# Moving the zero fill of a DRAM scratch tensor behind the last stack that the attention front writes

**Trace summary.** One profiled execution on the slowest core, in us unless ns is written; L12 is line 12 of the kernel. 1 busy time (PEld: TensorE's weight loads), 2 busy tenths in 40 slices (PEclk: granted clock), 3 DMA queues, 4 the chain that ended last, 5 costly groups with the idle time before them and its releaser, 6 DMA issues.

```text
span 319.3 us, 6876 instructions
## 1 busy us (share of the span) xinstructions
PE 246.8 (77%) x1769; PEld 166.3 (52%) x1769; DVE 188.8 (59%) x627; ACT 126.3 (40%) x290; POOL 135.2 (42%) x372
## 2 busy tenths in 40 slices
PE   0095711599999999999999999720599999999981
PEld 0084600366666666766666675410256565666561
DVE  6959993355556576666657664343066655566650
ACT  2077610344444445445445544320044433334330
POOL 1543430001102654446265446655216556555662
PEclk9999975555555555555555555555599999999998
DMA  6696899055433464533546402501202211121000
GB/s 187 205 291 199 191 345 249 8 169 97 119 101 60 160 136 168 128 90 124 97 165 133 165 35 87 179 1 66 83 20 57 71 50 50 52 67 45 22 4 0
DMA packets 32439, 35.74 MB, mean 112 GB/s; under 512 B 2835, under 2 KB 27284, under 8 KB 32416
## 3 DMA queue, kind: packets, MB, share of 16 engines
q1 hardware_dynamic: 30096, 30.92, 35.9%
q0 software_dynamic: 1504, 3.17, 3.1%
q10 hardware_dynamic: 816, 1.39, 1.6%
HBM read 22.77 MB, written 12.95 MB: 112 GB/s over the span
## 4 chain that ended last, share of the span: by engine, by line
PE 65%; DVE 10%; issue 10%; POOL 5%; DMA 4%; ACT 2%; DVEq 1%; POOLq 1%; ACTq 0%; SPq 0%
PE bank L962 14%; PE bank L849 10%; PE bank L829 9%; PE bank L840 8%; PE bank L972 6%; PE bank L857 5%; PE bank L980 3%; PE bank L927 3%; DMA qk_stacked<-b_sb 2%; PE bank L918 2%; PE bank L910 2%; PE bank L877 1%; ACT attT L577 1%; DVE w_sb L655 1%; DVE rowmax L663 1%
## 5 line engine op out<-in xcount | busy, mean ns | idle before, releaser
L663 DVE TENSOR_REDUCE rowmax<-bank 128x4 f32<-128x512 f32 x64 | 43.6, 686 | 20.6 <-PE bank L829 20.6
L556 ACT ACTIVATE probsT<-bank 128x512 f32<-128x512 f32 x64 | 38.1, 597 | 41.2 <-PE bank L840 40.3
L962 PE MATMUL bank<-w_sb,gotT 128*128 x92 | 46.5, 629 | 5.9 <-issue 4.5
L840 PE MATMUL bank<-qk 51*128 51x128 bf16 x256 | 39.5, 309 | 10.4 <-DMA qk<-maxT 10.4
L829 PE MATMUL bank<-qk 48*128 48x128 bf16 x256 | 38.6, 304 | 5.0 <-DVE rowmax L663 4.4
L849 PE MATMUL bank<-probsT,vpad 128*32 128x128 f32 x512 | 42.1, 421 | 0.0
L774 DVE TENSOR_TENSOR gate<-bank,b_sb 128x512 f32<-128x512 f32 x23 | 15.9, 692 | 40.6 <-PE bank L962 40.6
L840 PEld LDWEIGHTS bank<-qk 51*128 51x128 bf16 x256 | 27.3, 141 | 14.4 <-DMA qk<-maxT 10.7
L829 PEld LDWEIGHTS bank<-qk 48*128 48x128 bf16 x256 | 25.3, 135 | 15.9 <-issue 11.0
L509 POOL TENSOR_TENSOR base<-got,b_sb 128x128 f32<-128x128 f32 x23 | 17.0, 738 | 36.8 <-DVE final L782 36.1
L470 POOL TENSOR_TENSOR var<-mv,eps 128x1 f32<-128x1 f32 x16 | 3.1, 192 | 68.0 <-DVE mv L693 67.9
(11 more groups left out here) (174 smaller groups left out, 475.3 us busy)
## 6 DMA issues: line engine op xcount, KB each, us to landing
qk<-qk_stacked SPq DMA_DIRECT2D x16, 384.0 KB, 6.6
b_sb<-b SPq DMA_DIRECT2D x9, 512.0 KB, 5.5
w_sb<-w SPq DMA_DIRECT2D x8, 512.0 KB, 3.5
qk_stacked<-w_sb SPq DMA_DIRECT2D x4, 768.0 KB, 7.9
qk_stacked<-b_sb SPq DMA_DIRECT2D x4, 768.0 KB, 7.7
tile_rows<-empty SPq DMA_DIRECT2D x1, 2967.0 KB, 11.8
got<-tile_rows SPq DMA_DIRECT2D x23, 129.0 KB, 2.1
w_sb<-w SPq DMA_DIRECT2D x8, 256.0 KB, 3.7
```

The source lines that it names most:

```text
L556: a.activation(probsT[f][:, :], bank[2 + f % 2][:, :], ACT.Exp, scale=float(HD) ** -0.5).then_inc(probs_ok, 1)
L663: v.tensor_reduce(rowmax[w][:, 4 * f:4 * f + 4], bank[f % 2][:, :].rearrange("t (j k) -> t j k", j=4), X, ALU.max).then_inc(max_ok, 1)
L840: last = t.matmul(bank[2 + f % 2][:, j * S:(j + 1) * S], this_qk[lo:lo + DEPTH, 1, i, :], this_qk[lo:lo + DEPTH, 0, i, :], start=True, sto ...
L962: last = t.matmul(bank[2 * u + k][:, :], gotT[u][:, :], w1_sb[:, bass.ds(e * (2 * F) + k * F, F)], start=True, stop=True)
```

**Timings so far.**

| | us |
|---|---|
| median of 3 runs | 320.7 (320.58 to 321.95) |
| the profiled execution's own time | 321.76 |
| its span in the profile | 319.3 |

**Computes.**

```python
x = x + xattn(_layernorm(x), ctx_1024, ctx_1024, Wq, bq, Wk, bk, Wv, bv, Wo, bo)   # 16 heads, head width 8
x = x + ffn(_layernorm(x), router_w, router_b, w1, b1, w2, b2)

# inside xattn
scores = jnp.einsum('bhqd,bhkd->bhqk', qh, kh) / jnp.sqrt(jnp.float32(Hd))
attn = jax.nn.softmax(scores, axis=-1)
out = jnp.einsum('bhqk,bhkd->bhqd', attn, vh)

# inside ffn
logits = jnp.einsum('bsd,de->bse', x, router_w) + router_b
top1 = jnp.argmax(jax.nn.softmax(logits, axis=-1), axis=-1)
for i in range(E):
    h = jnp.einsum('bsd,df->bsf', x, w1[i]) + b1[i]
    a, g = jnp.split(h, 2, axis=-1)
    y = jnp.einsum('bsh,hd->bsd', a * jax.nn.sigmoid(g), w2[i]) + b2[i]
    out = out + jnp.where((top1 == i)[..., None], y, 0.0)
```

**Change tried.** The zero fill is no longer issued ahead of the first stack write, but right behind the write of the last pair's stack and ahead of SyncE's wait for the stack writes. GpSimd no longer waits for it ahead of all slots, but in the sixth slot, ahead of the first scatter.

```diff
             sp.wait_ge(consts, 1)
             sp.wait_ge(in_ctx, 16)
-            sp.dma_start(tiles_dram.rearrange("(j s) w -> s j w", s=S),
-                         empty[:, :].unsqueeze(1).to_broadcast([S, TILES, WIDTH])).then_inc(tiles_empty, 16)
             for u in range(2):
                 write_parts(u, u, 0, first_out)
             sp.wait_ge(first_out, 32)
@@
             load_qk(1, 1)
             write_parts(PAIRS - 1, 1, PAIRS // 2 - 1, qk_out)
+            sp.dma_start(tiles_dram.rearrange("(j s) w -> s j w", s=S),
+                         empty[:, :].unsqueeze(1).to_broadcast([S, TILES, WIDTH])).then_inc(tiles_empty, 16)
 
             sp.wait_ge(qk_out, 16 * (PAIRS - 2))
 
@@
                 if u == 1 and before(b, 5):
                     find_jumps(pool, g, p)
                     find_places(pool, g, p)
+                    if isinstance(b, int) and b == 5:
+                        pool.wait_ge(tiles_empty, 16)
                     scatter_rows(p - 2, c)
-            pool.wait_ge(tiles_empty, 16)
             run_slots(pool, slot_fn)
```

**Outcome.** Change in run time: +2.1%.

| | before | after |
|---|---|---|
| median, us | 321.32 (320.58 to 322.3, 4 runs) | 327.77 (327.51 to 329.43, 4 runs) |
| ratio to before | | 1.021, 95% interval 1.0161 to 1.0258 |
| the profiled execution's own time | 321.76 | 328.0 |
| its span | 319.3 | 326.3 |

What follows compares the result with a forecast made beforehand. The prediction took the stretch in which everything waits for SyncE's queue as the bound: the fill there delays the copy TensorE waits for. 320.7 + 8.5 = 329.2 us, range 326.5 to 332.0.

Steps and rivals of the forecast that it cites:

- the path: Before attention: TensorE, idle 10.40 us on the first copy of the row maxima, waits longer with the fill ahead on SyncE's queue.
- nothing would give the delay back: After the late start: TensorE is busy nearly without a gap until 200 us, so the 7.5 to 10.5 us stay lost.
- the clock would not change in the stretch: In the stretch before attention: the clock is 0.50 already, so the longer idle costs none there.
- the delay: First copy of the row maxima: lands at 66.5 to 70 us, not 59.2, adding 7.5 to 10.5 us, likeliest 8.5.
- a gain in the front: At the fill's old place: GpSimd's wait, already met, and some traffic are removed, worth 0 to 0.5 us.
- the copies pass the fill: Rival: 6 KB copies pass the fill, TensorE starts at 59.5 us, total 320.5 us; chance of within 0.5% 0.05.
- the queue as the cause: Before attention: the fill stands between last stack write and first maxima copy on SyncE's queue, adding 7.5 to 10.5 us.

**Why the prediction was right, and where its cause was too narrow.**

**The main cause.** Before TensorE can start the attention, SyncE writes the last stack of q and k parts to memory and then copies 6 KB of row maxima, for which TensorE waits. The change put the fill's 2967 KB (3.04 MB) between the two, in the one stretch in which all engines wait for a transfer. The 6 KB copy took 8.56 us instead of 2.12 us, TensorE stood idle for 17.45 us instead of 10.40 us, and the time went from 321.32 to 327.77 us. With 1.585 MB of the fill early and only 1.453 MB of it late, TensorE started 4.71 us earlier than with the whole fill late and the kernel took 323.75 us: the loss follows the bytes, at about 337 GB/s. With the whole fill back at its old place, and only GpSimd's wait for it moved, the kernel took 320.81 us, ratio 0.9994 (0.9977 to 1.001): the place alone costs the time.

**Right: the path.** The forecast was 329.2 us in a range of 326.5 to 332.0, from a delay of TensorE's start that nothing gives back; measured were 327.77 us. It was read from one wait, TensorE's idle 10.40 us that this copy ended. That nothing would give the delay back held: from the first transposed scores (the matmuls that wait for the copy) to the end of the span it is 260.1 us before and 259.9 us after. The forecast that the clock would not change in the stretch held at 0.50.

**Mis-sized: the delay.** It was put at 7.5 to 10.5 us, likeliest 8.5. TensorE started 7.12 us later (66.37 against 59.25 us), and the median grew by 6.45 us, so this term lies under its own lower bound; the total stayed in its range. The fill's data did start at about 56 us, but three sizes were too high. The fill ran at 339 GB/s and not 318, so its 3.04 MB took about 9.0 us (at 318 GB/s they would be 9.6 us; the 9.3 us of the forecast took 2967 KB as 2.967 MB). The copy was allowed 1 to 2 us behind the last bytes; it landed at 66.33 us, when the traffic, still 156 GB/s from 65 to 66 us, had just died down:

```profile
64.00:65.00 1.00, 0.00 (x0) 0.00 (x0) 0.00 (x0) 0.00 (x0) 0.00 (x0) 0.50 0.99 257
65.00:66.00 1.00, 0.00 (x0) 0.00 (x0) 0.00 (x0) 0.00 (x0) 0.00 (x0) 0.50 0.56 156
66.00:67.00 1.00, 0.63 (x7) 0.63 (x8) 0.00 (x0) 0.00 (x0) 0.00 (x0) 0.50 0.04 13
```

And the upper bound took the fill's whole 11.8 us from issue to landing as the time of its bytes and added the copy's landing to it. The copy had been issued at 57.77 us, so it seems that most of its own 2.12 us passed while the fill was running. The run with half of the fill late fits: its 1.453 MB at 337 GB/s are 4.3 us, but it delayed TensorE by only 2.4 us. In both the delay is the bytes' time less about 1.9 us.

**Nothing came of it: a gain in the front.** Up to 0.5 us was allowed there for the removed traffic. The first stack write went out at 24.71 us, against 24.63 us before, and the last at 50.09 us, against 49.90 us: the fill had cost nothing at its old place, and taking it away gave nothing.

**Ruled out: the copies pass the fill.** That was the strongest way to no change, 320.5 us. On SyncE's queue the copy landed when the fill's traffic had died down. From another queue it did pass, about 4 us ahead of the end of the traffic, but only after 6.17 us.

**Too narrow: the queue as the cause.** The prediction spoke of the same queue. With the fill issued by ScalarE on its own queue at the same moment as the copies, the copy still took 6.17 us and the kernel 325.67 us, 4.6 us above the kernel before. With the fill issued behind the first copies, the next slot's copies were caught instead: 327.93 us on SyncE's queue, 326.85 us on ScalarE's. So most of the loss comes from what both queues share, and 1 to 2 us from the order within one queue; only in the first case, 2.1 us between 327.77 and 325.67 us, do the runs of the two kernels not overlap. The Trainium skill, in "DMA: Bandwidth & Descriptors", section "Issuing engines are not separate DMA queues", says that transfers run on the same 16 engines and interleave whichever engine starts them; the run with both issued at once agrees, with 4.05 of the 6.44 us of the copy's delay kept. What makes a 6 KB copy wait for 6 to 7 us there was not taken apart: whether it is the transfer engines, how they take turns, how the transfers' descriptors are made, or the memory behind them stays open.

**What to carry to other kernels.**

Before a large transfer is moved, look at what the new place's next small transfer releases: a copy of a few KB, if an engine waits for it, brings that engine most of the time of the bytes ahead of it (here 7.1 us of delay for 9.0 us of bytes). Putting the large one on another queue gave back 2 us of the 6.5, and putting it behind the small one only moved the wait to the next slot's copy. Leave it where no engine waits for a transfer (here from 13 to 25 us, in which it cost nothing), or cut it: taking the first 1.585 MB out of the stretch brought the median down by 4.0 us.

**What the runs showed of the hardware that was not expected.**

- A 6 KB copy issued on an otherwise empty queue in the middle of a 3 MB transfer from another queue took 6.84 us, and 6.17 us when both were issued together, against 1.95 to 2.12 us alone. That is less than behind the transfer on its own queue (8.56 us), but not by much.
- Loads issued while a large transfer runs delay its end, from the same queue or another: the 3 MB transfer landed 13.2 and 13.0 us after its issue with 1280 KB of loads issued during it, and 10.9 and 11.0 us without.
- A small copy ahead of such loads may be delayed too: with them behind it the copy took 9.01 us, without them 7.05 us, with the same fill ahead of it. It is one pair of profiles, the longer copy from the slowest execution of its kernel and the shorter from the fastest of the other, so this is not shown.
